# A new order of work in the edge slots of a graph attention layer: exponents, node maxima, last sums, turned one-hots

**Trace summary.** One profiled execution on the slowest core, in us unless ns is written; L12 is line 12 of the kernel. 1 busy time (PEld: TensorE's weight loads), 2 busy tenths in 40 slices (PEclk: granted clock), 3 DMA queues, 4 the chain that ended last, 5 costly groups with the idle time before them and its releaser, 6 DMA issues. The chain is left out here.

```text
span 1964.4 us, 43339 instructions
## 1 busy us (share of the span) xinstructions
PE 1502.1 (76%) x11515; PEld 1134.2 (58%) x11515; DVE 1266.1 (64%) x4196; ACT 964.7 (49%) x2663; POOL 923.6 (47%) x992
## 2 busy tenths in 40 slices
PE   5635777777767777777767777776855999999997
PEld 4424665656656565565656566542843676666665
DVE  6535777777767777777767777759871554455444
ACT  4655666666566666666666565612671111211221
POOL 0275766666666666566666666106002422332211
PEclk9857888888888888888888888888556999999999
DMA  6353433333333333333333333133367713323300
GB/s 208 120 136 87 107 94 96 92 96 90 94 90 93 90 93 96 84 101 89 96 93 90 96 92 93 24 99 115 86 133 205 211 59 79 102 86 92 98 8 7
DMA packets 136386, 192.53 MB, mean 98 GB/s; under 512 B 53461, under 2 KB 103488, under 8 KB 136124
## 3 DMA queue, kind: packets, MB, share of 16 engines
q0 software_dynamic: 46400, 128.83, 24.3%
q1 hardware_dynamic: 89276, 62.03, 11.9%
q10 hardware_dynamic: 576, 0.39, 0.1%
HBM read 164.75 MB, written 35.61 MB: 102 GB/s over the span
## 5 line engine op out<-in xcount | busy, mean ns | idle before, releaser
L663 POOL DMA_INDIRECT G<-table,srcs x784 | 748.3, 954 | 406.6 <-issue 217.3
L808 PE MATMUL bank<-x_sb,oh 128*128 128x264 f32 x1968 | 654.6, 483 | 190.9 <-DVE x_sb L1023 190.9
L808 PEld LDWEIGHTS bank<-x_sb,oh 128*128 128x128 f32 x1968 | 437.1, 238 | 290.9 <-issue 210.3
L1023 DVE TENSOR_TENSOR x_sb<-G,bank 128x1024 f32<-128x1024 f32 x246 | 300.3, 1221 | 31.5 <-issue 16.7
L1626 ACT ACTIVATE G<-bank,b1s 128x465 f32<-128x465 f32 (+1 forms) x128 | 85.5, 668 | 384.1 <-PE bank L1599 384.1
L720 ACT ACTIVATE dist<-iota_n,drel 128x128 bf16<-128x128 f32 x820 | 247.7, 387 | 0.1
L1046 DVE TENSOR_TENSOR acc<-acc,bank 128x264 f32 x246 | 105.5, 429 | 169.6 <-PE bank L808 163.2
L1567 POOL DMA_INDIRECT out<-ohT,tabs x64 | 67.3, 1051 | 283.0 <-DVE ohT L1679 270.5
L757 PE MATMUL bank<-dmb,ohT 128*128 128x16 bf16 x2952 | 87.1, 170 | 105.7 <-DVE dmb L947 99.5
L704 ACT COPY ohT<-bank 128x768 bf16<-128x768 bf16 x164 | 123.0, 801 | 78.4 <-PE bank L777 78.4
L757 PEld LDWEIGHTS bank<-dmb,ohT 128*128 128x128 bf16 x2952 | 79.7, 96 | 138.9 <-DVE dmb L947 97.4
(11 more groups left out here) (263 smaller groups left out, 2426.4 us busy)
## 6 DMA issues: line engine op xcount, KB each, us to landing
G<-table,srcs POOLq DMA_INDIRECT x784
acc<-in_L_ffn_w SPq DMA_DIRECT2D x8, 1024.0 KB, 7.5
table<-hrow SPq DMA_DIRECT2D x49, 132.0 KB, 1.7
rows_d<-G SPq DMA_DIRECT2D x7, 899.5 KB, 13.4
out<-rows_d SPq DMA_DIRECT2D x1, 6250.0 KB
rows_d<-acc SPq DMA_DIRECT2D x6, 1024.0 KB, 8.5
G<-in_x SPq DMA_DIRECT2D x3, 1664.0 KB, 17.1
w1f<-in_L_ffn_w SPq DMA_DIRECT2D x4, 1024.0 KB, 5.4
```

The costliest lines, as they stand in the source:

```text
L663: pool.indirect_dma_start(Gf2[:, o:o + ROW], None, table, bass.IndirectOffsetOnAxis(srcs[:, w * SUB + j:w * SUB + j + 1], 0)).then_inc(s_g ...
L808: mm = pe.matmul(bAG[u % 2][:, 0:ROW], oh[:, r % 2, j, :], W[:, j * ROW:(j + 1) * ROW], start=(s == 0), stop=(s == SUB - 1))
L1023: dve.tensor_tensor(W4[:, u * SUB:(u + 1) * SUB].rearrange("p s h g -> p (s h) g")[:, :, 0:HC], g, e.unsqueeze(2).to_broadcast([P, SUB * H ...
```

**Old kernel.**

| what | value |
|---|---|
| time, median of 3 (lowest to highest) | 1966.55 us (1965.8 to 1968.28) |
| profiled execution: time, span | 1966.13 us, 1964.4 us |
| granted TensorE clock, mean over the span | 0.86 |
| exponents' activation (L688), 82 times: first and last start | 130.9 us, 1297.5 us |
| busy: PE, DVE, ACT, POOL | 76%, 64%, 49%, 47% |

**Reference program.**

```
h = (x @ W).reshape(N, H, C)                      # N=6250, H=8, C=32
alpha = leaky_relu(a_src[src] + a_dst[dst], 0.2)  # 100000 edges x 8 heads
amax  = segment_max(alpha, dst)
ex    = exp(alpha - amax[dst])
denom = segment_sum(ex, dst)
out   = segment_sum(h[src] * (ex / (denom[dst] + 1e-16)), dst)
```

**Patch.** The lists of ScalarE, TensorE and VectorE are put in another order. `turn_oh` (turning the one-hots) and `copy_oht` move from lag 0 to lag 1. VectorE does `with_dst` to `bounded` at once, `accumulate([2])` comes after `weigh([0])`, the node maxima and their split come before `accumulate([0])` and `weigh([2])`, and `last_marks` to `last_max_part` come at the end. TensorE does `node_max` and `turn_oh` ahead of `total(0)`. The pair of accumulation banks alternates with the batch as well, the block registers of VectorE exist twice, and both builders of one-hots wait for the turning two batches back.

```diff
@@ -725,6 +725,7 @@
                     act.wait_ge(a_dist, t + 1)
                     wait_for(act, p_nm, t - 1)
                     wait_for(act, a_f32, t - 1)
+                    wait_for(act, p_oh, 2 * (t - 1))
                     act.activation(ohb[:, r % 2, NJ - NA:NJ, :], dist[:, :, :], ACT.Relu, scale=-1.0, bias=1.0).then_inc(a_one, 1)
 
                 def one_hots_f32(t, r, n):
@@ -740,8 +741,8 @@
                 act.wait_ge(d_tab, 12)
                 act.wait_ge(s_tabs, 80)
                 slots(act, NBATCH, PH, [
-                    (2, scale_old), (0, take_asrc), (2, exps), (0, copy_mask), (0, one_hots), (0, one_hots_out),
-                    (1, one_hots_f32), (0, take_adst), (0, copy_oht(0)), (0, copy_oht(1))])
+                    (2, scale_old), (2, exps), (0, take_asrc), (0, copy_mask), (1, copy_oht(0)), (1, copy_oht(1)),
+                    (0, one_hots), (0, one_hots_out), (1, one_hots_f32), (0, take_adst)])
 
             @block.tensor
             def _(pe):
@@ -805,14 +806,14 @@
                             wait_for(pe, d_acc, UN * t + u - 1)
                         for s in range(s0, s0 + PW):
                             j = u * SUB + s
-                            mm = pe.matmul(bAG[u % 2][:, 0:ROW], oh[:, r % 2, j, :], W[:, j * ROW:(j + 1) * ROW],
+                            mm = pe.matmul(bAG[(r + u) % 2][:, 0:ROW], oh[:, r % 2, j, :], W[:, j * ROW:(j + 1) * ROW],
                                            start=(s == 0), stop=(s == SUB - 1))
                         mm.then_inc(p_agg, 1)
                     return f
 
                 slots(pe, NBATCH, PH, [
-                    (0, turn), (1, node_max), (2, total(0)), (0, turn_max), (2, total(1)), (2, total(2)), (0, turn_oh(0)), (0, turn_oh(1)),
-                    (2, total(3)), (1, spread), (2, total(4)), (2, total(5))])
+                    (0, turn), (1, node_max), (1, turn_oh(0)), (1, turn_oh(1)), (2, total(0)), (2, total(1)), (0, turn_max),
+                    (2, total(2)), (2, total(3)), (1, spread), (2, total(4)), (2, total(5))])
 
             @block.vector
             def _(dve):
@@ -877,6 +878,7 @@
                             dve.wait_ge(d_drel, t + 1)
                             wait_for(dve, p_nm, t - 1)
                             wait_for(dve, a_f32, t - 1)
+                            wait_for(dve, p_oh, 2 * (t - 1))
                         o = dve.tensor_scalar(ohb[:, r % 2, j, :], iota_n[:, :], drel[:, r % 2, j:j + 1], None, ALU.is_equal)
                         if j == NJ - NA - 1:
                             o.then_inc(d_oh, 1)
@@ -1002,14 +1004,14 @@
                     wait_for(dve, a_so, t - 1)
                     dve.tensor_tensor(dfm[:, r % 2], mold[:, :], mfv[:, :, 1], ALU.subtract).then_inc(d_c, 1)
 
-                regs_b = [dve.alloc_register(f"dve_b{u}") for u in range(2 * UN)]
+                regs_b = [[dve.alloc_register(f"dve_b{i}_{u}") for u in range(2 * UN)] for i in range(2)]
 
                 def blocks(t, r, n):
-                    row_regs(dve, regs_b, t)
+                    row_regs(dve, regs_b[r % 2], t)
 
                 def weigh(us):
                     def f(t, r, n):
-                        _, off = split_regs(dve, regs_b)
+                        _, off = split_regs(dve, regs_b[r % 2])
                         for u in us:
                             if u == 0:
                                 dve.wait_ge(a_ex, t + 1)
@@ -1025,7 +1027,7 @@
                     return f
 
                 def rescale(t, r, n):
-                    b, _ = split_regs(dve, regs_b)
+                    b, _ = split_regs(dve, regs_b[r % 2])
                     dve.wait_ge(a_so, t + 1)
                     wait_for(dve, d_acc, UN * t)
                     own(dve, gate_dve)
@@ -1043,7 +1045,7 @@
                             dve.wait_ge(p_agg, NQ * t + (u + 1) * NQ // UN)
                             own(dve, gate_dve)
                             a = acc[:, bass.ds(b[u] * ROW, ROW)]
-                            dve.tensor_tensor(a, a, bAG[u % 2][:, 0:ROW], ALU.add).then_inc(d_acc, 1)
+                            dve.tensor_tensor(a, a, bAG[(r + u) % 2][:, 0:ROW], ALU.add).then_inc(d_acc, 1)
                     return f
 
                 def zeroed(t, r, n):
@@ -1051,13 +1053,13 @@
                         dve.wait_ge(a_zero, NB // ZT)
 
                 slots(dve, NBATCH, EIR, [
-                    (0, edge_marks), (0, shift_bias), (2, zeroed), (0, scan_marks), (2, with_dst), (2, alpha), (0, one_hot(0)),
-                    (2, less_max), (3, accumulate([2])), (2, bounded), (2, blocks), (0, one_hot(1)),
-                    (1, presence), (2, weigh([0])), (2, rescale), (0, scan), (1, candidates), (1, of_superstep),
-                    (1, with_adst), (2, weigh([1])), (0, last_marks), (1, leaky), (1, running), (0, last_max),
-                    (2, accumulate([0])), (1, final), (0, last_max_part(0)), (1, before), (1, node_max_part(0)), (2, weigh([2])),
-                    (0, last_max_part(1)), (1, change), (1, node_max_part(1)), (2, accumulate([1])), (0, last_max_part(2)),
-                    (1, node_max_part(2)), (0, last_max_part(3)), (1, node_max_part(3))])
+                    (0, edge_marks), (0, scan_marks), (2, with_dst), (2, alpha), (2, less_max), (2, bounded),
+                    (0, one_hot(0)), (0, one_hot(1)), (0, shift_bias), (2, blocks),
+                    (2, weigh([0])), (1, presence), (3, accumulate([2])), (2, zeroed), (2, rescale), (1, candidates), (0, scan), (1, of_superstep),
+                    (1, with_adst), (2, weigh([1])), (1, leaky), (1, running), (1, final), (1, before), (1, node_max_part(0)),
+                    (1, change), (1, node_max_part(1)), (1, node_max_part(2)), (2, accumulate([0])), (1, node_max_part(3)),
+                    (2, weigh([2])), (0, last_marks), (0, last_max), (0, last_max_part(0)), (0, last_max_part(1)),
+                    (2, accumulate([1])), (0, last_max_part(2)), (0, last_max_part(3))])
 
         ti = tabs[:, 0:NT]
         w1f = sb("w1f", [P, KD, F])
```

**Estimate beforehand.** The prediction took a round trip between in-order TensorE and VectorE to bound the edge slots, with gathering as a floor of 11.8 us a slot. Keeping 1.2 us over 82 slots saves 98 us, giving 1868 us, range 1820 to 1945.

**Effect.** Slower: a run takes 5.2% more time than it did.

The changed kernel takes 2069.29 us (2065.11 to 2070.98) against 1966.17 us before (each the median of four runs): a ratio of 1.052, 95% interval 1.0501 to 1.0538. It is slower by 103 us.

A forecast was written before the change was run, and what follows sets the result against it.

The forecast's parts named there:

- No engine is full, the slot is a round trip: Edge slots of 14.4 us: TensorE busy about 10.6, VectorE 10.5; the two wait for each other in turn.
- The old waits would go: TensorE's sums waited 2.3 us a slot for weighed rows, VectorE's accumulations 2.0 for sums; most of the 2.0 goes.
- The exponents' argument would be formed in about 1.0 us, and the first weighing come about 1.4 us earlier: VectorE's list: four operations of about 0.25 us put side by side; before, the last step began 2.4 us after the first.
- TensorE has the last sums, the node maxima and the turning to do in that time, where it stood idle: TensorE's list: this work would fill its idle time while exponents and first weighing come about 1.4 us earlier.
- The strongest way to slower: VectorE's list: weighings, node maxima and spread in sequence lengthen the round trip 0.4 us a slot, 2000 us; slower overall 0.11.
- A gain of 1.2 us a slot: Edge slots: the saving counted as kept after some waits return; 82 x 1.2 is 98 us, giving about 1868 us.

**Why the prediction was wrong.**

The main cause of the measured outcome: the change puts the exponents on ScalarE's list ahead of the copies of the gathered a_src columns. ScalarE works in order and waits there for VectorE; the copies, with 1.4 us of index loads before them, come after. TensorE's transposes wait 400.0 us for them, and VectorE waits 140.1 us (28.6 before) for the node maxima that TensorE makes behind the transposes. With that one entry put back and all the rest of the change kept, the kernel took 1905.57 us, against 2069.29 with the whole change and 1966.34 for the kernel before beside it. In this order of the other lists the entry costs 164 us; the rest of the change gains 61. VectorE's wait for the node maxima was then 7.9 us: 132 us less, most of the 164. TensorE's wait for the copies is not itself the price: with only the index loads put ahead of the exponents it was still 281.5 us, VectorE's wait was 29.8 us, and the kernel took 1944.81 us, less than the kernel before.

Point by point:

- **No engine is full, the slot is a round trip: held.** After the change TensorE was busy for 204.68 us of 300 us and VectorE for 211.88 us (221.77 and 218.96 before); neither became full, and the time still rose.
- **The old waits would go: held in part.** Accumulations idled 83.6 us in place of 169.6, and 56.6 us with the entry put back. TensorE's sums waited 16.1 us for weighed rows in place of 190.9, but only because TensorE came late to them for another reason: with the entry put back they wait 177.5 us again, and that kernel is the faster one.
- **The exponents' argument would be formed in about 1.0 us, and the first weighing come about 1.4 us earlier: held on VectorE's list.** The four steps took 1.08 us (807.38 to 808.46), and from their start to the first weighing it took 2.55 us (807.38 to 809.93) in place of 3.88 (812.12 to 816.00).
- **"TensorE has the last sums, the node maxima and the turning to do in that time, where it stood idle": this step failed.** It means the time in which VectorE and ScalarE form the exponents. TensorE could not do the node maxima and the turning then, because both stand behind the transposes in its list, and these wait for copies that ScalarE now makes after the exponents. Work meant to run beside the exponents was put behind them; with the entry put back it does run beside them (node maxima from 809.77 to 810.83 us, exponents at 810.36). The prediction followed VectorE's and TensorE's lists and never followed ScalarE's, though the change moves its entries too.
- **The strongest way to slower: weighings, node maxima and the spread's inputs follow each other on VectorE's list and lengthen the round trip by 0.4 us a slot, to 2000 us. It was not that.** With VectorE's list left as changed and ScalarE's entry put back the kernel is faster than before. The price was also short: the entry costs 2.0 us a slot (164 us over 82).
- **A gain of 1.2 us a slot (1868 us in all) was too much for the rest as well.** With the entry put back the slot is 13.69 us (82 exponents from 132.1 to 1241.0 us), 0.71 us less than 14.40. VectorE is then busy 240.80 us of 300, about 11.0 us a slot against 10.5 before: it idles 1.2 us a slot less, but 0.5 us of that goes into busy time. Its work did not grow: its operations' own times add up to 12.6 us a slot, 12.8 before (a sum over 600 to 900 us, taken per slot), so fewer of them overlap. Why was not tried; it may be that in the new order more small operations stand behind the one they depend on.

That the node maxima are on the round trip is shown by a kernel that makes them later on TensorE: with the first two sums put ahead of them the changed kernel took 2274.81 us, 206 us more, and VectorE's wait for them was 326.6 us, 186.5 us more. That the place on ScalarE is enough by itself is shown on the kernel before: with only its exponents moved ahead of the copies it took 2278.26 us, 312 us more. That it costs more there fits VectorE's old list, where the first weighing too stands behind the node maxima: in the slot read it began 4.73 us after the exponents, in place of 1.24 us.

The Trainium skill, page "TensorE: Matmul & The Clock Gate", section "Architectural detail: the array is 16× 32×32, not 1× 128×128", states that ScalarE and VectorE take their queues strictly first in, first out. The traces agree: with the exponents first, the copies started at 810.46, after exponents that had themselves waited 2.99 us, and with the copies first they were done at 806.74, before the argument was begun at 809.25.

**What to carry to other kernels.**

When work is reordered over several in-order engines, follow one round trip through the list of every engine that the change touches, and ask at each entry what it now stands behind: an entry that waits long belongs behind those that feed another engine and are ready already. A wait that goes away on one engine (TensorE's sums, 190.9 to 16.1 us) says nothing of the gain: here it went in the slower kernel and stayed, at 177.5 us, in the faster one. The wait to watch was VectorE's for the node maxima, which rose and fell with the time. Index loads of an entry are part of its latency; where they depend on nothing that is waited for, they can be put ahead of the wait, which alone won 124 us here.

**What the runs showed of the hardware.**

Loading seven indices into ScalarE's registers takes most of a stretch of 1.43 us in which its compute part does nothing and which the trace shows as issue time. The two load instructions, for one index and for six, took 289 and 751 ns in the median. Putting these loads ahead of the wait won 1.52 us a slot.

TensorE's granted clock in the slot shown, from the busy times by stretch of the kernel after:

```profile
core 0: us, PE busy (x) PEld busy (x) DVE busy (x) ACT busy (x) POOL busy (x), PEclk, DMA share, GB/s
808.40:811.10 2.70, 0.00 (x0) 0.00 (x0) 1.71 (x4) 1.09 (x5) 0.00 (x0) 0.96 0.00 0
811.10:814.00 2.90, 2.85 (x51) 2.76 (x52) 0.89 (x5) 0.85 (x2) 1.72 (x2) 0.50 0.15 28
```

TensorE had waited 4.08 us for the copies; then the transposes, node maxima and turning ran at 0.50, the 1.2 GHz level, and the transpose took 0.42 us. With the copies put first the same work began after a wait of 0.61 us and ran at 1.00, the 2.4 GHz level, the transpose in 0.29 us:

```profile
809.40:811.60 2.20, 2.09 (x50) 1.75 (x50) 1.30 (x6) 1.03 (x4) 1.59 (x3) 1.00 0.42 117
```

From the first transpose to VectorE's step on the node maxima the changed kernel needs 1.61 us; in the other the node maxima end 1.39 us after it (809.44 to 810.83). So by an estimate from these two slots the lower clock adds about 0.2 us a slot up to that step, a small part of the 2.0 us; it came after the wait, and no run tried it by itself. The turning behind it took 1.44 us in place of 0.83, and what that adds was not separated. The Trainium skill, page "TensorE: Matmul & The Clock Gate", section "Part 1: The HAM clock gate (the "warmup" mystery)", gives the same two levels, the lower one for an idle engine. The rows agree: 0.50 after the wait of 4.08 us, 1.00 after that of 0.61 us.
